# A join without GpSimd's drain, and three weight chunks fewer cast ahead in DRAM

### What is the reference?

```python
def _L0_attn_ref(residual, Wq, Wk, Wv, Wo, bq, bk, bv, bo):   # 16 heads of 64, 2048 tokens
    q = jnp.einsum('bsd,hda->bhsa', residual, Wq) + bq[None, :, None, :]
    ...
    masked = jnp.where(causal, scores, jnp.float32(-100000.0))
    pattern = jax.nn.softmax(masked, axis=-1)
    ...
    out = jnp.einsum('bsha,had->bsd', z, Wo) + bo

def _L0_ffn_ref(x, w_router, w1, b1, w2, b2):                 # 8 experts, 1024 -> 4096 -> 1024
    probs = jax.nn.softmax(logits, axis=-1)
    sel = jnp.argmax(probs, axis=-1)
    ...
    for e in range(n_experts):
        h = jax.nn.relu(xt @ w1[e] + b1[e])
        y = h @ w2[e] + b2[e]
        m = (sel_t == e).astype(xt.dtype) * wgt_t
        out = out + m[:, None] * y

x = _layernorm(x + _L0_attn_ref(x, ...), axis=-1)
x = _layernorm(x + _L0_ffn_ref(x, ...), axis=-1)
```

### Which lines change?

Attention's program ends without draining GpSimd. Chunks 8, 21 and 43 leave the list of those cast ahead, so that 27 chunks (54 halves) remain, all of them cast during attention, and the three are cast on loading. The casts between the scatters are gone.

```diff
-PRE = [7, 8] + list(range(9, 64, 2))
+PRE = [n for n in range(7, 64, 2) if n not in (21, 43)]
...
-    with nc.Block() as blk:
+    with nc.Block(no_gpsimd_drain=True) as blk:
...
                 gp.indirect_dma_start(
                     xs_h[:, :], bass.IndirectOffsetOnAxis(ap=slot_i[:, k:k + 1], axis=0),
                     x1t[k][:, :], None).then_inc(s_sc[k], 16)
-                if k < 6:
-                    cast_weights(gp, NCV - 6 + k, 8)
                 if k == 9:
```

### What does the profiler show before the change?

One profiled execution on the slowest core, in us unless ns is written; L12 is line 12 of the kernel. 1 busy time (PEld: TensorE's weight loads), 2 busy tenths in 40 slices (PEclk: granted clock), 3 DMA queues, 4 the chain that ended last, 5 costly groups with the idle time before them and its releaser, 6 DMA issues.

```text
span 1575.4 us, 22903 instructions; the slowest of 8 cores (1521.4 to 1575.4 us)
## 1 busy us (share of the span) xinstructions
PE 1260.4 (80%) x7240; PEld 654.8 (42%) x7240; DVE 623.1 (40%) x1185; ACT 659.9 (42%) x1034; POOL 265.6 (17%) x590
## 2 busy tenths in 40 slices
PE   4999989999989988637771089897999698978695
PEld 1434444444444443213330064553665365554452
DVE  6245777777777778105561110300230022030211
ACT  1223777777787777833331041220432042231220
POOL 3113333334333320200110000000110010010000
PEclk9999999999999999979785589998999899989898
DMA  9997999999999999987999787998999999999940
GB/s 150 128 111 94 121 114 113 112 117 111 115 115 109 110 124 165 173 117 153 119 109 122 123 239 188 220 224 175 240 213 263 212 258 220 260 220 263 214 126 30
DMA packets 32712, 251.63 MB, mean 160 GB/s; under 512 B 4920, under 2 KB 5048, under 8 KB 15808
## 3 DMA queue, kind: packets, MB, share of 16 engines
q0 software_dynamic: 21696, 163.66, 75.0%
q1 hardware_dynamic: 10880, 86.18, 17.7%
HBM read 375.64 MB, written 88.13 MB: 294 GB/s over the span
## 4 chain that ended last, share of the span: by engine, by line
PE 38%; another core or an unknown queue 6%; DMA 5%; issue 3%; ACT 1%; DVE 1%; POOL 0%; DVEq 0%; SPq 0%; ACTq 0%; POOLq 0%
PE ps_all L878 18%; PE ps_all L861 17%; DMA xs<-arena 3%; DMA arena<-x 2%; PE ps_all L826 1%; PE ps_all L871 1%; ACT arena L951 1%; PE ps_all L791 1%; DMA arena<-xs 0%; PE ps_all L823 0%; DVE arena L1029 0%; ACT arena L960 0%; DVE arena L984 0%; ACT arena L940 0%
## 5 line engine op out<-in xcount | busy, mean ns | idle before, releaser
L603 DVE TENSOR_REDUCE arena<-ps_all 128x1 f32<-128x512 f32 (+1 forms) x512 | 334.9, 672 | 151.5 <-PE ps_all L441 110.6
L582 ACT ACTIVATE arena<-ps_all 128x1024 bf16<-128x1024 f32 x320 | 277.7, 891 | 103.0 <-PE ps_all L466 100.6
L861 PE MATMUL ps_all<-arena 128*128 128x320 bf16 (+1 forms) x2048 | 270.4, 295 | 62.2 <-issue 37.3
L960 ACT ACTIVATE arena<-ps_all,arena 128x320 bf16<-128x320 f32 x256 | 134.8, 527 | 440.5 <-PE ps_all L861 439.7
L878 PE MATMUL ps_all<-arena 128*128 128x512 bf16 x1280 | 280.8, 382 | 5.5 <-DMA arena<-w 5.5
L861 PEld LDWEIGHTS ps_all<-arena 128*128 128x128 bf16 x2048 | 198.1, 100 | 135.6 <-issue 66.4
L441 PE MATMUL ps_all<-arena 128*128 128x512 bf16 (+3 forms) x640 | 210.8, 348 | 43.0 <-DVE arena L603 34.5
L878 PEld LDWEIGHTS ps_all<-arena 128*128 128x128 bf16 x1280 | 125.2, 98 | 160.6 <-issue 13.4
L466 PE MATMUL ps_all<-arena 128*128 128x512 bf16 (+3 forms) x640 | 171.2, 350 | 16.6 <-ACT arena L582 16.5
L413 PE MATMUL ps_all<-arena 128*128 128x512 bf16 x512 | 138.8, 385 | 32.6 <-DMA arena<-xt 15.4
L482 PE MATMUL ps_all<-arena 128*128 128x512 bf16 (+3 forms) x640 | 149.6, 349 | 0.2
(11 more groups left out here) (126 smaller groups left out, 1012.1 us busy)
## 6 DMA issues: line engine op xcount, KB each, us to landing
arena<-w POOLq DMA_DIRECT2D x34, 2048.0 KB, 43.0
wcb<-w POOLq DMA_DIRECT2D x60, 1024.0 KB, 38.0
arena<-wcb SPq DMA_DIRECT2D x30, 2048.0 KB, 24.3
arena<-xs SPq DMA_DIRECT2D x8, 1028.0 KB, 13.3
arena<-x SPq DMA_DIRECT2D x16, 512.0 KB, 23.7
xs<-arena SPq DMA_DIRECT2D x8, 514.0 KB
arena<-wqk POOLq DMA_DIRECT2D x8, 512.0 KB, 35.4
arena<-xt POOLq DMA_DIRECT2D x4, 1024.0 KB, 28.7
```

Of the source, the lines that this page charges most:

```text
L582: a.activation(PT[s % NPT][:, 0:w], ps_st[s % 2][:, 0:w], AF.Exp, bias=0.0, scale=1.0).then_inc(s_ex, 1)
L603: v.reduce_max(MX[gg % 2][:, j, 1 - h, p:p + 1], ps_s[n % 2][:, 0:w], AX.X).then_inc(s_sr, 1)
L861: ii = t.matmul(work_f32(w)[:, 0:cols], ring8(n)[:, dc, (fc % 8) * 128:(fc % 8 + 1) * 128], XTe[:, dc, 0:cols], start=(dc == 0), stop=(dc ...
L960: a.activation(hT[:, fc, :], work_f32(w)[:, 0:CAP], AF.Relu, bias=b1s[:, e, fc:fc + 1], scale=1.0).then_inc(s_wev, 1)
```

### What were the times without the change?

| Quantity, core 4 | Value |
|---|---|
| TensorE matmul busy | 1260.4 us, 80% |
| ScalarE busy | 659.9 us, 42% |
| VectorE busy | 623.1 us, 40% |
| GpSimd busy | 265.6 us, 17% |
| GpSimd's (software) queue | 163.66 MB, 75.0% of 16 engines' span |
| SyncE's (hardware) queue | 86.18 MB, 17.7% of 16 engines' span |
| Halves cast into `wcb` | 60, 1024 KB each, 38.0 us from issue to landing |
| Chunks cast on loading | 34, 2048 KB each, 43.0 us |
| Chunks fetched from `wcb` | 30, 2048 KB each, 24.3 us |

### What was predicted before the run?

The prediction saw the join and the scatters' queue delaying the stretch between attention and the experts, whose stage is full of transfers. Terms -17 - 27 - 15 + 20 = -39 us gave 1535 us, range 1514 to 1558.

### Did it help?

The edit saved 3.1% of the run time.

The changed kernel takes 1525.41 us, the median of three runs (1522.03 to 1527.07). The ratio to the kernel before is 0.9688, 95% interval 0.9653 to 0.9722: it is faster by 48.6 us. The slowest core of the profiled execution is now core 7 and no longer core 4; in the other two runs it is core 3 and core 4.

What follows compares the result with a forecast made beforehand.

Steps and rivals of the forecast that it cites:

- The join of the two programs: Between attention's last VectorE work and the next program: without GpSimd's drain, 2 us remain of an 18.87 us wait, -17 us.
- The wait for token tile 15: Among the scatters: without the six queued casts, scatter 5 lands some 10 us after issue and the tile is in time, -27 us.
- The landing of the last scatter: Before the experts start: its 29.6 us should halve, one weight chunk still being ahead of it, -15 us.
- What the experts give back: Among the transfer-bound experts: three chunks cast on loading cost at most 25 us more; 20 taken, as TensorE has slack.
- The way to the other side: Experts bound by weight stream alone wait out the earlier start; three cast loads starve the ring, about 1582 us; slower 0.05.

### Why was the prediction right, and where it was not?

The forecast was 1535 us with a range of 1514 to 1558, and the kernel took 1525.41. The main cause is the earlier start of the experts, 53.5 us on the mean core, that is, the mean over the eight cores of one execution (908.4 to 854.9), while their stage, whose transfers are close to full, grew by only 17.0 us (638.0 to 655.0). Two things made the start earlier, and the runs put them apart: with GpSimd's drain at the end of attention put back alone the experts start 17.8 us later, and with the six half-chunk casts put back between the scatters (the drain left out) 37.2 us later. So the mechanism was right. On the mean core the terms add up to 36.5 us, where 39 were forecast; that the time fell by 48.6 lies with core 4, the slowest before, and part of that was luck.

- **The join of the two programs, forecast -17 us for the drain: right on core 4, somewhat large for the others.** VectorE's wait there fell from 18.87 to 0.43 us on core 4, and the first scatter went out 16.0 us earlier. Core 4 had the longest wait of the eight (8.3 to 18.9 us); on the mean core it fell from 13.5 to 0.4. With the drain alone put back the kernel took 1541.2 us, a ratio of 0.983 to the kernel before against 0.969 for the changed one.
- **The wait for token tile 15, which could be loaded only when scatter 5 had landed behind the casts, forecast -27 us: right.** GpSimd's wait ahead of the thirteenth scatter fell from 33.53 to 6.21 us on core 4, and on the mean core the stretch from the first scatter to the last went from 131.8 to 103.2 us, 28.6 less, all of it between the tenth scatter and the thirteenth. The forecast priced a half-chunk cast at 9.4 us by a rate of 112 GB/s while casts alone run; of the 33.7 MB in that stretch 26.2 were casts, but from 200 to 400 us, where 21.0 of 22.8 MB were, the rate was 114, so the price stands as an estimate.
- **Core 4 gained 6.2 us more there than the mean core, and that was luck.** Its stretch from the first scatter to the last went from 134.1 to 99.3 us, 34.8 less. From the sixth scatter to the tenth it took 37.8 us before and 28.8 after, at a mean granted clock of 0.76, that is partly at 1.2 GHz, and of 0.99, nearly all at 2.4 (core 4, before and then after; the columns end with the granted clock, the DMA share and GB/s):

```profile
774.55:812.35 37.80, 29.71 (x151) 12.13 (x149) 19.46 (x77) 11.47 (x25) 4.47 (x5) 0.76 1.12 103
...
758.54:787.33 28.79, 20.56 (x144) 9.76 (x143) 19.48 (x77) 11.50 (x25) 3.80 (x4) 0.99 0.26 93
```

The casts do not account for it: with the same casts there, cores 1 and 5 of the kernel before took 28.7 us at 0.99, and with the casts behind all scatters core 3 took 39.4 us at 0.67. TensorE had been busy 3.80 and 2.98 of 5 us in the two stretches before the clock fell at about 765 us; in the changed kernel, with 2.98 to 4.40 of 5 us, it kept 1.00 from 755 to 785 us, so no row shows why it fell.
- **The landing of the last scatter, forecast -15 us: right in kind, somewhat large.** It fell from 29.59 to 16.01 us on core 4, and from the last scatter to the first expert's matmuls the mean core needs 10.5 us less (41.0 to 30.5). Together the three make a start 63.7 us earlier on core 4 and 53.5 on the mean core, where 59 were forecast.
- **What the experts give back, forecast +20 us: near for the mean core, too large for the core that counted.** Three chunks loaded as float32 go with 17.0 us on the mean core, and with those three fetched as bf16 without a cast the stage went back to 640.3 us. Core 4, however, needed only 7.3 us more (661.6 to 668.9), and the other runs agree: 668.1 with the drain put back, 660.8 with the casts between the scatters, 662.6 without the three loads. Why it pays less than the mean core is not shown. This is the term that was mis-sized: core 4 gained 56.4 us where 39 were forecast, 12.7 of the difference from this term and 4.7 from the start. The end then passed to others, as core 7, core 3 and core 4 came last in the three runs, and 48.6 us show in the time.
- **The way to the other side, that the experts wait out the whole earlier start and the kernel ends at 1582 us (a figure given without its working), did not come.** The stage of the experts has nearly the same length whenever it starts, 651.8 us for a start at 872.7 (drain put back) and 655.0 for one at 854.9, both with the same transfers.

One conclusion that lies near is wrong, and I held it until it was tried: that it was only the casts' place in the scatters' queue that cost. With the six casts issued behind all scatters the experts started as early as in the changed kernel, at 852.3 us, but their stage took 685.8 us and the kernel 1550.8, no better than with the casts between the scatters (1548.8). Of these two places each makes another stage pay. Leaving the casts out is cheaper than either: three chunks loaded in float32 cost 14.7 us more than three fetches, and the six casts that make the fetches possible cost 37.2 or 45.6. Casts spread singly over the experts' stage were not tried, so that there is no good place for them is not shown.

### What carries over to other kernels?

Split a kernel into the stretch before its transfer-bound stage and that stage: what makes the stage start earlier counts nearly in full (14.6 of 17.8 us for the drain), and what adds transfers to it is paid there (45.6 us when six half-chunk casts were moved to its start). Look at what shares a queue with small transfers that a chain waits for, and ask not only where bulk work can be moved but whether it has to be done at all. Where the metric is the slowest core, work out the sum on several cores: here the stage grew by 7.3 us on one and by 25.7 on another (core 7, from 633.8 to 659.5).

### What did the runs show of the hardware?

Half a chunk cast in DRAM at the start of the experts costs some 7.6 us, an estimate: a sixth of the 45.6 us between stages of 685.8 and 640.2, which holds the delay of the loads queued behind the casts too. SyncE's fetches feel GpSimd's casts as well: with the six casts issued at the start of the experts' stage, fetches of cast chunks from the DRAM buffer `wcb` issued from 855 to 935 us took 28.4 to 38.6 us to land (the median of each core), against 10.8 to 24.1 in the changed kernel. The Trainium skill says in "DMA: Bandwidth & Descriptors", section "Issuing engines are not separate DMA queues", that transfers of all engines end up on the same 16 DMA engines and interleave; the share of 1.00 from 900 to 1000 us beside these slower fetches agrees with it. I had not expected the transfers to stand at 38% of their time while the scatters run and yet six casts to cost this much in both places tried: in front of the scatters' landings they hold up the start, and at the start of the experts they meet a full stage.
